# Moving h1 rows and choice weights into five groups of 128 tokens for the end of a mixture-of-experts layer

### What does this kernel compute?

```python
patches = _patchify(x)                                   # (16, 36, 768), 16x16 patches
h = concat([class_token, patches @ W.T + b], axis=1) + pos_embedding    # (16, 37, 256): 592 tokens
...
Q, K, V = rope(h @ Wq.T + bq), rope(h @ Wk.T + bk), h @ Wv.T + bv
A = softmax(causal(Q @ K.T / sqrt(256)))
h = layernorm(h + (A @ V) @ Wf.T + bf)                   # h1
...
router_logits = h @ gate                                 # 8 experts
routing_weights, selected = top_k(router_logits, 2)      # softmax over the two
tok_w = einsum('bsk,bske->bse', softmax(routing_weights), onehot(selected))
hid = silu(h @ experts_w1[e]) * (h @ experts_w3[e])      # 256 -> 1024
out = sum over e of (hid @ experts_w2[e]) * tok_w[..., e]
h = layernorm(h + out)
```

### What does the change do?

Behind pass 4, as soon as the choice weights are there, ten transfers copy the rows of h1 with the weights and the last expert's places (263 columns) from groups of 111 tokens into `tok_row`, groups of 128 (the fifth has 80); `tok_row` takes the room of `qk`. The selection moves from behind pass 3 to behind pass 5, and the choice weights keep their place. Sums, selection, last products, norm and stores go by five groups; each has one store, issued by SyncE. Two sums instead of three stand ahead of the last pass. `mix2`, `mix3` and `out_sb` have tiles of their own.

```diff
+SHARES_TURN = 4
+PIECES = 10
 HOME_COL, LATE_COL, XW = D, D + 1, D + 2
+SHARE_COL, LAST_SHARE_COL, LAST_PLACE_COL, ROW_W = XW, XW + 2, XW + 4, XW + 5
+TG = -(-TOK // 128)
+TAIL = [min(128, TOK - g * 128) for g in range(TG)]
...
+def pieces():
+
+    for g in range(NG):
+        t = g * GT
+        while t < g * GT + GROUP[g]:
+            end = min((t // 128 + 1) * 128, g * GT + GROUP[g])
+            yield g, t - g * GT, t // 128, t % 128, end - t
+            t = end
...
+        h1_row = sb("h1_row", [GROUP_P[0], NG, ROW_W])
+        h1_x = h1_row[:, :, 0:XW]
...
-        choice_w = sb("choice_w", [GT, 2, NG])
+        choice_w = h1_row[0:GT, :, SHARE_COL:SHARE_COL + 2].rearrange("p g k -> p k g")
...
+        tok_row = qk[:].rearrange("p a b t -> p (a b t)")[:, 0:TG * ROW_W].rearrange("p (g c) -> p g c", c=ROW_W)
+        sel = sb("sel", [128, TG, WIDTH[LAST]], BF16)
+        selT = sb("selT", [WIDTH[LAST], TOK])
...
-        mix = sb("mix", [GT, NG, D])
-        mix2 = v_sb
-        mix3 = resid
-        out_sb = pre
+        y_tok = patch_sb[:].rearrange("p h k t -> p (h k t)")[:, 0:TG * 2 * D].rearrange("p (g k d) -> p g k d", g=TG, k=2)
+        late_tok = sb("late_tok", [128, TG, D])
+        mix = sb("mix", [128, TG, D])
+        mix2 = sb("mix2", [128, TG, D])
+        mix3 = sb("mix3", [128, TG, D])
+        out_sb = sb("out_sb", [128, TG, D])
...
+                if p == SHARES_TURN:
+                    sp.wait_ge(s_last_w, 1)
+                    for g, p0, tg, q0, n in pieces():
+                        sp.dma_start(tok_row[q0:q0 + n, tg, :], h1_row[p0:p0 + n, g, :]).then_inc(s_tok_row, 16)
...
-                for g in range(NG):
-                    n = GROUP_P[g]
-                    sp.dma_start(y_tok[0:n, g], homes[g * GT:g * GT + n]).then_inc(done(g), 16)
+                for g, n in enumerate(TAIL):
+                    sp.dma_start(y_tok[0:n, g], homes[g * 128:g * 128 + n]).then_inc(done(g), 16)
...
-            for g in range(NG):
-                finished(sp, g, s_out, s_out_late)
-                for p0, p1 in parts(g)[0:2 if g < BY_SYNC else 1]:
-                    sp.dma_start(out_rows[g * GT + p0:g * GT + p1, :], out_sb[p0:p1, g, :]).then_inc(s_out_dram, 16)
-            sp.wait_ge(s_out_dram, 16 * 2 * NG)
+            for g, n in enumerate(TAIL):
+                if g in TAIL_BY_VECTOR:
+                    sp.wait_ge(s_out_late, TAIL_BY_VECTOR.index(g) + 1)
+                else:
+                    sp.wait_ge(s_out, g + 1)
+                sp.dma_start(out_rows[g * 128:g * 128 + n, :], out_sb[0:n, g, :]).then_inc(s_out_dram, 16)
+            sp.wait_ge(s_out_dram, 16 * TG)
             sp.wait_ge(s_zeros, 16 * ZERO_DMAS)
...
 
-            for g in range(NG):
-                n = GROUP[g]
+            for g, n in enumerate(TAIL):
                 if g >= 4:
                     pe.wait_ge(s_mix2, g - 3)
                 if g == 0:
                     pe.wait_ge(s_selT, 1)
                     pe.wait_ge(s_yr, E)
-                pe.matmul(bank[0:n, g % 4, 0:D], selT[:, g, 0:n], y_last[:], start=True, stop=True).then_inc(s_last_mm, 1)
+                pe.matmul(bank[0:n, g % 4, 0:D], selT[:, g * 128:g * 128 + n], y_last[:], start=True, stop=True).then_inc(s_last_mm, 1)
...
-            for g in range(NG + 1):
-                if g < NG:
-                    root(g, s_mv2, s_std2)
-                if g >= 1 and g - 1 not in BY_VECTOR:
-                    normalise(g - 1, mix2, out_sb, s_shift2, s_out)
-            for g in range(BY_SYNC, NG):
-                finished(act, g, s_out, s_out_late)
-                p0, p1 = parts(g)[1]
-                act.dma_start(out_rows[g * GT + p0:g * GT + p1, :], out_sb[p0:p1, g, :]).then_inc(s_out_dram, 16)
...
+            tail_root(0)
+            for g in range(TG):
+                if g + 1 < TG:
+                    tail_root(g + 1)
+                if g not in TAIL_BY_VECTOR:
+                    tail_normalise(g)
...
 
-                w = WIDTH[LAST]
-                for g in range(NG):
-                    last = dve.tensor_scalar(sel[:, g, :], iota[:, 0:w], place_last[:, g:g + 1], None, ALU.is_equal)
+                dve.wait_ge(s_tok_row, 16 * PIECES)
+                for g, n in enumerate(TAIL):
+                    last = dve.tensor_scalar(sel[0:n, g, :], iota_last[0:n, :], tok_row[0:n, g, LAST_PLACE_COL:LAST_PLACE_COL + 1], None, ALU.is_equal)
                 last.then_inc(s_sel, 1)
...
-                if p == 3:
+                if p == SHARES_TURN:
+                    choice_weights()
+                if p == SHARES_TURN + 1:
                     select_last()
-                if p == 4:
-                    choice_weights()
-
-            for k in range(SUMS_AHEAD + MT, 2 * NG):
+
...
+            for g, n in enumerate(TAIL):
                 dve.wait_ge(s_last_mm, g + 1)
                 dve.wait_ge(s_mix3, g + 1)
-                dve.scalar_tensor_tensor(out=mix2[0:n, g, :], in0=bank[0:n, g % 4, 0:D], scalar=last_w[0:n, 1, g:g + 1],
+                dve.scalar_tensor_tensor(out=mix2[0:n, g, :], in0=bank[0:n, g % 4, 0:D], scalar=tok_row[0:n, g, LAST_SHARE_COL + 1:LAST_SHARE_COL + 2],
                                          in1=mix3[0:n, g, :], op0=ALU.mult, op1=ALU.add).then_inc(s_mix2, 1)
                 if g >= 1:
-                    aggregate(g - 1, s_mv2)
+                    tail_aggregate(g - 1)
                 if g >= 2:
-                    one_over_std(g - 2, s_std2, s_rstd2)
-                residual(g, mix2, s_mix2)
-            one_over_std(NG - 2, s_std2, s_rstd2)
-            aggregate(NG - 1, s_mv2)
-            normalise(BY_VECTOR[0], mix2, out_sb, s_rstd2, s_out_late)
-            one_over_std(NG - 1, s_std2, s_rstd2)
-            normalise(BY_VECTOR[1], mix2, out_sb, s_rstd2, s_out_late)
+                    tail_one_over_std(g - 2)
+                tail_statistics(g)
+            tail_one_over_std(TG - 2)
+            tail_aggregate(TG - 1)
+            tail_normalise(TG - 2)
+            tail_one_over_std(TG - 1)
+            tail_normalise(TG - 1)
```

More of the change, by code:

```diff
@@ L51 @@
 LATE = LAST - 1
-SUMS_AHEAD = 3
+SUMS_AHEAD = 2
 SPLIT = NG // 2
@@ L58 @@
 BY_VECTOR = (NG - 2, NG - 1)
-BY_SYNC = 2
+TAIL_BY_VECTOR = (TG - 2, TG - 1)
 WARM = 6
@@ L143, in vit_layer @@
         iota = cst[0:GT, C_IOTA:C_IOTA + SLOTS]
+        iota_last = cst[:, C_IOTA:C_IOTA + WIDTH[LAST]]
         spare = cst[:, C_SLOT:C_SLOT + 2]
@@ L153, in vit_layer @@
         blank = sb("blank", [128, 2, XW])
-        ident_b = sb("ident_b", [GT, GT], BF16)
+        ident_b = sb("ident_b", [128, 128], BF16)
         warm_b = sb("warm_b", [128, 512], BF16)
-        eps_col = sb("eps_col", [GT, 1])
+        eps_col = sb("eps_col", [128, 1])
         unread = sb("unread", [1, 3])
@@ L181, in vit_layer @@
         shift = sb("shift", [GT, NG])
-        h1_x = sb("h1_x", [GROUP_P[0], NG, XW])
+        h1_row = sb("h1_row", [GROUP_P[0], NG, ROW_W])
+        h1_x = h1_row[:, :, 0:XW]
         h1 = h1_x[0:GT, :, 0:D]
@@ L212, in vit_layer @@
         second_at = sb("second_at", [GT, NG])
-        place_last = sb("place_last", [GT, NG])
+        place_last = h1_row[0:GT, :, LAST_PLACE_COL]
         l1 = sb("l1", [GT, NG])
@@ L222, in vit_layer @@
         last_first = sb("last_first", [GT, 2, NG])
-        last_w = sb("last_w", [GT, 2, NG])
+        last_w = h1_row[0:GT, :, LAST_SHARE_COL:LAST_SHARE_COL + 2].rearrange("p g k -> p k g")
         sel0 = rope_t[0:GT].rearrange("p a b c -> p (a b c)")[:, 0:NG * SLOTS].rearrange("p (g s) -> p g s", g=NG)
-        sel = sb("sel", [GT, NG, WIDTH[LAST]], BF16)
-        selT = sb("selT", [WIDTH[LAST], NG, GT])
+        tok_row = qk[:].rearrange("p a b t -> p (a b t)")[:, 0:TG * ROW_W].rearrange("p (g c) -> p g c", c=ROW_W)
+        sel = sb("sel", [128, TG, WIDTH[LAST]], BF16)
+        selT = sb("selT", [WIDTH[LAST], TOK])
         y_last = sb("y_last", [WIDTH[LAST], D])
@@ L239, in vit_layer @@
         y_sb = sb("y_sb", [SLOT_T, 2, ST, D])
-        y_tok = patch_sb[0:GROUP_P[0]].rearrange("p h k t -> p (h k t)")[:, 0:NG * 2 * D].rearrange("p (g k d) -> p g k d", g=NG, k=2)
-        late_tok = sb("late_tok", [GROUP_P[0], NG, D])
-        mix = sb("mix", [GT, NG, D])
-        mix2 = v_sb
-        mix3 = resid
-        out_sb = pre
+        y_tok = patch_sb[:].rearrange("p h k t -> p (h k t)")[:, 0:TG * 2 * D].rearrange("p (g k d) -> p g k d", g=TG, k=2)
[4 more added lines that the diff above has]
+        out_sb = sb("out_sb", [128, TG, D])
+        stats2 = sb("stats2", [128, TG, 6])
+        mv2 = sb("mv2", [128, TG, 2])
+        std2 = sb("std2", [128, TG])
+        rstd2 = sb("rstd2", [128, TG])
+        shift2 = sb("shift2", [128, TG])
         s_front = [sem(f"s_front{k}") for k in range(KP // 2)]
@@ L324, in vit_layer @@
         s_selT = sem("s_selT")
-        s_y_tok = [sem(f"s_y_tok{g}") for g in range(NG)]
-        s_late_tok = [sem(f"s_late_tok{g}") for g in range(NG)]
+        s_tok_row = sem("s_tok_row")
```

(108 more changed lines are left out.)

### Where does the old version spend its time?

The page is one execution under the profiler, slowest core; times in us unless marked ns, Lnnn a source line. Parts: engine busy times, 40 slices in busy tenths (PEclk is TensorE's granted clock), DMA queues, the critical chain, the costliest instruction groups (busy, mean ns, idle before and its releaser), DMA issues.

```text
span 184.0 us, 3008 instructions
## 1 busy us (share of the span) xinstructions
PE 171.9 (93%) x1093; PEld 154.9 (84%) x1093; DVE 74.1 (40%) x282; ACT 49.2 (27%) x141; POOL 38.7 (21%) x57
## 2 busy tenths in 40 slices
PE   7799999999999997899999999999999999999850
PEld 3477788857769996799999999999999999999720
DVE  0041784589781340223212412502402312347793
ACT  3000003958202211132032123113113123133273
POOL 6000373015057740040004004004004004012010
PEclk9999999999999999999999999999999999999997
DMA  6999999991018964990992496297298397452304
GB/s 128 337 413 338 407 382 372 380 368 47 0 31 248 418 265 121 377 347 19 345 353 75 139 388 236 61 418 265 72 409 280 81 417 260 130 147 64 110 17 115
DMA packets 14354, 43.16 MB, mean 235 GB/s; under 512 B 1967, under 2 KB 6386, under 8 KB 11138
## 3 DMA queue, kind: packets, MB, share of 16 engines
q1 hardware_dynamic: 13022, 40.40, 62.1%
q0 software_dynamic: 1216, 2.51, 4.2%
q10 hardware_dynamic: 100, 0.05, 0.1%
HBM read 32.59 MB, written 10.36 MB: 233 GB/s over the span
## 4 chain that ended last, share of the span: by engine, by line
PE 77%; DMA 6%; POOL 6%; DVE 4%; issue 3%; SPq 1%; ACT 1%; POOLq 0%; ACTq 0%; DVEq 0%
PE bank L782 34%; PE bank L871 15%; POOL x_rows L551 6%; PE bank L613 5%; PE bank L624 4%; PE bank L644 3%; DMA patch_sb<-patches 2%; DMA x_rows<-patch_sb,row_idx 2%; PE bank L889 2%; DMA xg<-x_rows 2%; PE bank L702 2%; PE bank L773 2%; PE bank L922 1%; PE bank L765 1%; PE bank L654 1%
## 5 line engine op out<-in xcount | busy, mean ns | idle before, releaser
L782 PE MATMUL bank<-xT,w_sb 128*128 128x208 f32 (+6 forms) x512 | 76.0, 307 | 0.9 <-DVE xT L1284 0.7
L782 PEld LDWEIGHTS bank<-xT,w_sb 128*128 128x128 f32 x512 | 73.8, 190 | 1.4 <-DVE xT L1284 0.9
L1393 DVE TENSOR_TENSOR hid<-gated,bank 128x208 f32<-128x208 f32 (+6 forms) x64 | 21.1, 330 | 73.3 <-ACT gated L1026 73.3
L871 PE MATMUL bank<-hid,w_sb 128*128 128x208 f32 (+5 forms) x224 | 34.6, 312 | 0.0
L1026 ACT ACTIVATE gated<-bank 128x208 f32<-128x208 f32 (+6 forms) x64 | 19.9, 311 | 53.8 <-PE bank L782 53.8
L871 PEld LDWEIGHTS bank<-hid,w_sb 128*128 128x128 f32 x224 | 33.2, 190 | 0.1
L563 POOL DMA_INDIRECT home_rows<-y_sb,home_idx x12 | 11.6, 966 | 76.8 <-ACT y_sb L1017 74.9
L613 PE MATMUL bank<-patch_sb,tok_w_sb 128*128 128x288 f32 x48 | 12.8, 420 | 1.1 <-DMA patch_sb<-patches 0.9
L613 PEld LDWEIGHTS bank<-patch_sb,tok_w_sb 128*128 128x128 f32 x48 | 9.2, 198 | 4.9 <-DMA patch_sb<-patches 2.6
L1007 ACT ACTIVATE yT<-bank 128x416 f32<-128x416 f32 (+5 forms) x7 | 3.2, 461 | 33.1 <-PE bank L871 33.1
L599 PE MATMUL bank<-warm_b 128*128 128x512 bf16 x23 | 8.1, 445 | 1.2 <-DVE warm_b L1080 1.2
(11 more groups left out here) (142 smaller groups left out, 162.6 us busy)
## 6 DMA issues: line engine op xcount, KB each, us to landing
w_sb<-w SPq DMA_DIRECT2D x24, 1024.0 KB, 7.2
x_rows<-blank SPq DMA_DIRECT2D x1, 5160.0 KB, 25.8
patch_sb<-patches SPq DMA_DIRECT2D x5, 288.0 KB, 5.2
home_rows<-y_sb SPq DMA_DIRECT2D x4, 320.0 KB, 9.8
patch_sb<-home_rows SPq DMA_DIRECT2D x5, 224.0 KB, 4.7
attn_w_sb<-attn_w SPq DMA_DIRECT2D x1, 1024.0 KB, 8.1
late_rows<-y_sb SPq DMA_DIRECT2D x2, 320.0 KB, 11.5
late_tok<-late_rows SPq DMA_DIRECT2D x5, 112.0 KB, 2.2
```

The source lines that it names most:

```text
L782: last = pe.matmul(bank[:, m % 4, which * SLOTS:which * SLOTS + width], w13_sb[:, par, which, c0:c0 + 128], x[:, k, 0:width], start=(k == ...
L871: last = pe.matmul(bank[:, 4, m * w:(m + 1) * w], w2_sb[:, par, t, m * 128:(m + 1) * 128], hid[:, t, 0:w], start=(t == 0), stop=(t == MT - 1))
L1393: dve.tensor_tensor(hid[:, m, 0:w], gated[:, m % 2, 0:w], bank[:, m % 4, SLOTS:SLOTS + w], ALU.mult).then_inc(s_hid, 1)
```

### What were the times without the change?

| what | before |
|---|---|
| time, median of 3 runs | 186.39 us (185.55 to 187.18) |
| profiled execution | 185.92 us, its span 184.0 us |
| TensorE busy | 171.9 us (93%) |
| VectorE busy | 74.1 us (40%) |
| ScalarE busy | 49.2 us (27%) |
| DMA, mean | 235 GB/s |

### What was expected?

The prediction took the tail to be bound by VectorE and the copies to delay nothing; 0.86 + 0.06 + 0.4 - 0.2 = 1.1 us saved. It forecast 185.3 us, 8 times in 10 between 184.3 and 186.6.

### Did it help?

New time over old: 1.0164, so slower.

| | before | after |
|---|---|---|
| time, median of 6 runs | 185.76 us (184.39 to 187.18) | 189.18 us (187.50 to 190.05) |
| profiled execution, its span | 185.92 us, 184.0 us | 189.53 us, 187.4 us |
| up to pass 6's first gate product | 149.12 us | 149.37 us |
| pass 6's gate products, until the transposition behind them | 8.37 us | 12.76 us |
| from there to the end of the last second product | 16.19 us | 15.95 us |

The kernel is slower: the ratio to the kernel before is 1.0164 (95% interval 1.0119 to 1.0209). Single slow runs are left out of the medians and ratios of the experiments: 192.07 us with the selection behind pass 6, 259.67 us with the copies issued by GpSimd, and 187.77 and 304.26 us of the kernel before beside the latter.

The account below looks back on a forecast made before the run.

Parts of the forecast that it names:

- The ten copies cost 10 x 0.34 us of issuing: Turn of pass 4 to pass 5: issuing the ten row copies takes 0.34 us each, behind the 135.85 load.
- thus until about 140: Turn of pass 4 to pass 5: the copies' issuing ends at about 140 us.
- Then no engine on the path waits for them.: Behind pass 5: the selection wants the copied rows only after gate products end near 144.9 us, so no wait.
- The prediction's rival: Pass 6: uneven copies take 16 us on few engines, selection waits until 155 or so, 188.3 us; slower by over 1%: 0.13.
- Its loss of 3 us in TensorE: Pass 6, in the rival: VectorE, waiting for the copies, holds up the products; TensorE loses about 3 us.
- the sum: Whole kernel: 0.86 + 0.06 + 0.4 - 0.2 = 1.1 us saved, all in the tail, with the copies costing nothing.
- The tail: End of the last expert's second product to the last store: bound by VectorE, forecast 1.1 us shorter.
- 0.86 us for one group less on VectorE: Tail: additions of the last share follow every 0.86 us whatever their rows; five groups instead of six save one interval.
- 0.06 for one transposition less: Tail, TensorE: the sixth transposition goes, about 0.06 us, since the chain of waits has 0.37 for six.
- 0.4 less and 0.2 more for the stores: Tail's end: last store issued right behind the normalisation, 0.4 us less; its 80 rows instead of 37, 0.2 us more.

### Why was the prediction wrong?

- **Main cause.** The ten copies inside SBUF, which bring the rows of h1 into groups of 128, cost far more of SyncE's queue and of the transfer engines than was summed, and two consumers stood behind them: VectorE's selection, which needs their rows, and the load of the last expert's rows, which SyncE issues behind them. TensorE stopped for the first of them in pass 6 (the seventh expert): its gate and up products took 12.76 us in place of 8.37. With the same ten copies issued by GpSimd and the selection moved one pass later, the changed kernel took 184.39 us, a ratio of 0.9935 to the kernel before; with them on SyncE's queue, and the selection at the head of pass 6, it took 189.18 us, 1.0164.
- **The step that failed: "The ten copies cost 10 x 0.34 us of issuing", "thus until about 140", "Then no engine on the path waits for them."** 0.34 us was the issue of a weight load, and the time that the copied rows are under way behind their issue was put at nothing. The ten issues took 10.46 us, 0.62 to 2.02 each, until 146.95; their packets were at work from 142.06, behind the weight load of pass 4, to 154.25. VectorE was free for the selection at 146.11 and began it at 155.10; the products behind it kept PSUM banks from TensorE, which idled for 2.54 us.
- **The prediction's rival had the mechanism, with some luck in its numbers.** The rival said that copies of uneven row counts go through few engines, with some 250 rows on one engine at 65 ns each, 16 us, so that the selection waits until 155 and the kernel takes 188.3 us. At the end the packets did begin at one engine's pace, 17 to 18 in a microsecond. But a packet took 47 ns, and the packets began at 142.06 and lasted 12.2 us: the rival's 155 met the measured 155.08 because a start some 3 us too early and a duration some 4 us too long cancelled. Its loss of 3 us in TensorE was too small: behind the idle stretch TensorE's granted clock averaged 0.71 over 5.7 us, about 1.65 us, and pass 6 lost 4.39 us in all. A kernel slower by over 1% was given a chance of 0.13, although the kernel before already splits its stores into rows in multiples of 16 and a rest.
- **What neither it nor the sum saw.** The load of the last expert's rows stands behind the copies too, and before it had landed only 3.73 us ahead of its use. With the selection moved one pass later and the copies left on SyncE, TensorE waited in the traced execution 3.74 us for that load in place of the selection, and the kernel was still slower (ratio 1.0116): the load was issued 3.5 us later, and took 3.9 us longer to land, mostly because the last eight of its 128 packets began 3.9 us behind the others. With the copies cut into multiples of 16 rows and rests, they landed 1.1 us behind the last issue, but twenty issues took 14.00 us, the load went out 6.7 us later against pass 5 than before, and TensorE waited 3.02 us (ratio 1.0227). So taking away only the first wait, or only the pile on one engine, did not help: each of the two consumers was seen to stop TensorE.
- **Are the larger groups slower?** No. The kernel before, with the ten copies, the wait and the selection's later place alone, took 190.63 us beside 186.68, a ratio of 1.0187; and with the larger groups and the copies off SyncE's queue the ratio was 0.9935. The wait is the copies'.
- **The tail was right in its main step, and its smaller terms cancelled in part.** The sum had 0.86 us for one group less on VectorE, 0.06 for one transposition less, and 0.4 less and 0.2 more for the stores, 1.1 us. Measured in the profiled executions: 0.24 us up to the last second product's end, 0.81 us from there to the last normalisation, and 0.19 us behind it, 1.24 us in all. The transposition was the term most mis-sized: there are 0.47 us between the first of the small transpositions and the last second product before, and 0.27 after. The stores' net of 0.19 us is luck in its parts: the last issue ends 0.50 us behind the last normalisation in place of 0.73 (0.23 us less, not 0.4), and the span ends 1.73 us behind that issue in place of 1.69 (0.04 us more, not 0.2).

What stays open is how much the two kinds of lateness, by the issue and by the backlog of one engine, cost the load each by itself. As an estimate from the traces, either one alone (3.5 or 3.9 us, with the selection moved) would have been about covered by the 3.73 us to spare; neither was run alone. Not run either were GpSimd's copies with the selection left behind pass 5, or SyncE's copies at an earlier place. Nor is the loss the same in each execution: one of the six of the changed kernel had a mean granted clock of 0.996 (0.981 in the profiled one) and took 189.16 us all the same, so how it divides into idleness and clock is shown for the profiled execution alone.

### What carries over to other kernels?

Before a transfer is called free because nothing nearby needs it, list everything that stands behind it: on the queue that issues it, on the engines that carry it, and in program order behind whoever waits for it; taking away the first wait may only show the next. Price a copy by its own issue and its own time under way, and not by another transfer's. Copies of odd row counts, as those of 17, 43 and 37 rows here, can pile up on few engines and hold up the last packets of a later load. Cutting them further buys engines with issue time (14.00 us in place of 10.46), so the queue that issues them must have the time to spare. A stall of TensorE can cost more than its idle time: 2.54 us of it became 4.39 here, with a lower granted clock behind it.

### What did the runs show of the hardware?

- A copy inside SBUF took SyncE's queue 0.65 us in the median of twenty, 0.66 for one of a single row of 1052 bytes, and 0.52 at the least; a load of 1 MB took 0.34. GpSimd issued ten such copies in 5.28 us, and they landed 1.9 to 7.7 us after their issue.
- A load of 129 KB issued behind the uneven copies landed after 11.8 to 12.0 us, behind the cut ones after 8.0, and without any on its queue after 7.9 to 8.7. Behind the uneven copies its last eight of 128 packets began 3.2 and 3.9 us after the others.
- TensorE's idle stretches of 2.54 us (the changed kernel), 3.02 us (copies cut) and 3.74 us (selection behind pass 6) were each followed by work at a lower granted clock, 0.71, 0.72 and 0.72 on average over 5.7 to 6.2 us.
